# Zeroing the slot rows in eight shares, loading half of the expert weights inside the tile loop, and layer-norm moments in three groups

## The chip, the cores and the metric

The kernel runs on one core of one Trainium2 chip. The metric is the device time of one execution, in microseconds (us). The time before is 1831.16 us, the median of three runs (1820.9, 1831.16 and 1831.56). The page and the trace come from one more execution, taken by the hardware profiler.

## The reference

A two-layer block works on `x` of 64 x 32 tokens with 256 features (2048 rows), and a context of 64 x 257 x 256. All arithmetic is in float32.

```
x = x + L0_xattn(layernorm(x), ctx)   # 16 heads, causal
x = x + L0_attn(layernorm(x))         # 16 heads, rotary, causal
x = x + L0_ffn(layernorm(x))          # 32 experts, top 1
x = x + L1_xattn(layernorm(x), ctx)   # 16 heads of 64, 257 context rows per batch
x = x + L1_attn(layernorm(x))         # softmax over axis 1
x = x + L1_ffn(layernorm(x))          # 8 experts, top 2

# L1_ffn
probs = softmax(x @ gate_w.T); topw, sel = top_k(probs, 2); topw /= sum(topw)
gate, up = split(x @ gate_up_w[e].T)             # 256 -> 2 x 1024
out += topw[e] * ((up * gelu(gate)) @ down_w[e].T)   # 1024 -> 256, for the two experts of a row
```

The change concerns the last line, `L1_ffn`, and where the work that prepares it is placed.

## The kernel before, in words

The program is a sequence of blocks. Within a block the engines run their own instruction streams and meet through semaphores; a block ends when all engines have ended it, and the next starts after that. The blocks of layer 1 are:

- `cross_attention` ("L1x"): eight passes of 256 rows (`XPASSES`), each with eight batches (`XB`). The first and the last pass are written out, the six between are a loop. For each batch SP issues three loads in one queue: `ctx_t` (L1292, one buffer), `ctx` (L1296) and `ctx_last_rows` (L1300, two buffers each). ScalarE casts `ctx_t` to a rounded copy (L1608), GpSimd makes the remainder (L1650), and then SP may load the next `ctx_t`. That cast stands in ScalarE's one stream, ahead of the copy of the mixed context out of PSUM (L1586).
- `small_attentions` for L1 ("L1a", tiles named `L_`): four passes of 512 rows (`CH`), software-pipelined, written out without a loop. TensorE's part is a long run of small matmuls (L437 of 32 x 32, L455 of 64 x 32). SP first loads the weights (L342), then runs `SlotTables.begin`: seven small tables, then a wait for a buffer of zeros that GpSimd has set (L772), then one DMA that writes 20,800 KB of zeros over the whole DRAM tensor `x_slots` (L1717), then one for 128 rows of `out`. After that it stores finished rows of `x` to `out` (L358).
- the router block of `routed_ffn1` ("L1fr"): SP issues the weights of experts 0 to 6 (L1750, L1751; 2048 and 1024 KB each). VectorE takes the moments of the 16 row tiles in two groups (4 and 12), GpSimd turns them into reciprocal deviations, ScalarE normalises `x` in place, TensorE turns it and forms the router's logits, VectorE picks two experts for each row and computes slots. GpSimd scatters the rows into `x_slots` with 32 indirect DMAs (L1997) and waits for all of them. The temporaries of this block stand in the place of the weights of expert 7.
- the tile block ("L1fe"): 39 tiles of 128 slots, each of one expert. The first eight tiles are written out, the rest are a loop. SP loads the rows of a tile from `x_slots` (L2048, two buffers) in one queue with everything else it issues; after tile 1 it loads expert 7. TensorE does, for a tile t: gate and up (L2071), then the transposes of the hidden values of tile t-1 (L2081), then the turn of the rows of tile t+1 (L2061), then the down product of tile t-1 (L2094). GpSimd adds each tile to `out` with an accumulating indirect DMA (L2142).

## Time and profile before

| | |
|---|---|
| median of the runs | 1831.16 us |
| the profiled execution | 1827.62 us |
| its span, first to last instruction | 1825.8 us |
| mean granted TensorE clock | 0.926 of full |
| TensorE matmul busy | 1556.2 us, 85% of the span |
| VectorE, ScalarE, GpSimd busy | 51%, 41%, 33% |
| moved by DMA | 148.91 MB, mean 82 GB/s |

The span is cut by the page into 40 slices of 45.6 us. The cross attention of layer 1 fills slices 9 to 24 (about 410 to 1136 us), the self attention of layer 1 slices 25 to 27, the router block slices 28 and 29 (1271 to 1339 us), and the tile block the rest. A timeline row gives the start in us, the length in us, the engine, the line, the operation, the tiles (output, arrow, inputs), the count, and in brackets how long the engine had been idle before and what ended that.

### The profile page before, as it was taken

How to read it: one execution, taken by the hardware profiler on the slowest of the kernel's cores; microseconds unless marked ns; L12 is line 12 of the kernel's file. 1: busy time of each engine (PE TensorE's matmuls, PEld its weight loads, DVE VectorE, ACT ScalarE, POOL GpSimd, SP SyncE). 2: the span in 40 equal slices, each digit the busy share in tenths (PEclk: the TensorE clock that was granted, in tenths of full speed). 3: DMA queues.
4: the chain of work that ended last, by engine and by line, in shares of the span. 5: the costliest groups of instructions: out<-in, count | busy, mean ns of one | idle time of the engine just before them, and what ended most of it. 6: DMA issues, size and time to landing. Idle time of an engine off the chain costs nothing. (4 is left out here: it accounts for less than half of the span.)

```text
span 1825.8 us, 35955 instructions
## 1 busy us (share of the span) xinstructions
PE 1556.2 (85%) x12206; PEld 1146.3 (63%) x12207; DVE 939.9 (51%) x2566; ACT 753.6 (41%) x1668; POOL 602.5 (33%) x589
## 2 busy tenths in 40 slices
PE   6998751857999999999999997885559999999997
PEld 3665541746878787888888886454426555555554
DVE  2678733445767676666757574476512222222222
ACT  4665320335666666666666664542211111111111
POOL 3567413553515242424333332443611111111111
PEclk9999955888999999999999999897579999999999
DMA  4000075742303121212122221941951111111111
GB/s 126 26 3 3 2 175 189 238 147 68 93 30 88 34 81 43 73 43 72 49 66 57 58 60 32 342 166 69 402 214 24 21 23 23 21 23 20 23 23 12
DMA packets 118825, 148.91 MB, mean 82 GB/s; under 512 B 18754, under 2 KB 106947, under 8 KB 116675
## 3 DMA queue, kind: packets, MB, share of 16 engines
q1 hardware_dynamic: 108498, 129.74, 23.0%
q0 software_dynamic: 10224, 17.78, 4.3%
q8 instruction: 67, 1.10, 0.3%
q14 instruction: 36, 0.29, 0.0%
HBM read 99.88 MB, written 47.61 MB: 81 GB/s over the span
## 5 line engine op out<-in xcount | busy, mean ns | idle before, releaser
L1309 PE MATMUL L1x_pS<-L1x_ctx_t_parts,L1x_queries_to_context 128*128 128x258 f32 x1536 | 212.3, 288 | 13.2 <-DVE L1x_probs L1542 12.2
L1309 PEld LDWEIGHTS L1x_pS<-L1x_ctx_t_parts,L1x_queries_to_context 128*128 128x128 f32 x1536 | 197.6, 191 | 19.3 <-DVE L1x_probs L1542 8.5
L1309 PE MATMUL L1x_pM<-L1x_qt_parts,L1x_ctx_parts 128*128 128x512 f32 x768 | 196.5, 404 | 14.1 <-DVE L1x_qt_parts L1531 12.6
L1650 POOL TENSOR_TENSOR L1x_ctx_t_parts<-L1x_ctx_t,L1x_ctx_t_parts 128x514 fp32r<-128x514 f32 x64 | 76.7, 1199 | 389.1 <-ACT L1x_ctx_t_parts L1608 389.1
L2142 POOL DMA_INDIRECT out<-L1fe_y,L1fe_rows x39 | 60.7, 1556 | 427.8 <-DVE L1fe_y L2190 416.9
L2124 ACT ACTIVATE all_x<-L1fe_pG 128x512 f32<-128x512 f32 x78 | 46.6, 597 | 336.5 <-PE L1fe_pG L2071 336.5
L1309 PEld LDWEIGHTS L1x_pM<-L1x_qt_parts,L1x_ctx_parts 128*128 128x128 f32 x768 | 140.2, 188 | 54.5 <-DVE L1x_qt_parts L1531 17.5
L1621 ACT ACTIVATE L1x_pS<-L1x_pS,L1x_neg_max 128x257 f32<-128x257 f32 x256 | 114.8, 449 | 100.8 <-DVE L1x_neg_max L1524 94.9
L2094 PE MATMUL L1fe_pY<-L1f_w_experts,all_x 128*128 x624 | 144.9, 385 | 9.3 <-ACT all_x L2132 9.2
L2071 PE MATMUL L1fe_pG<-L1f_w_experts,all_x 128*128 x312 | 148.6, 599 | 1.2 <-DVE all_x L2152 1.2
L2071 PE MATMUL L1fe_pU<-L1f_w_experts,all_x 128*128 x312 | 149.2, 601 | 0.1
L2183 DVE COPY all_x<-L1fe_pH 128x512 f32<-128x512 f32 x39 | 26.9, 691 | 226.1 <-PE L1fe_pH L2081 226.1
L2094 PEld LDWEIGHTS L1fe_pY<-L1f_w_experts,all_x 128*128 128x128 f32 x624 | 115.3, 190 | 32.5 <-issue 18.3
L1531 DVE TENSOR_TENSOR L1x_qt_parts<-L1x_pA,L1x_qt_parts 128x512 fp32r<-128x512 f32 x128 | 87.1, 686 | 72.6 <-ACT L1x_qt_parts L1580 72.6
L1524 DVE TENSOR_REDUCE L1x_neg_max<-L1x_pS 128x1 f32<-128x257 f32 x256 | 105.9, 418 | 27.1 <-PE L1x_pS L1309 27.1
L1542 DVE TENSOR_SCALAR L1x_probs<-L1x_pS,L1x_recips 128x256 f32<-128x256 f32 x256 | 112.1, 480 | 5.2 <-DVE L1x_recips L1538 0.3
L2071 PEld LDWEIGHTS L1fe_pU<-L1f_w_experts,all_x 128*128 128x128 f32 x312 | 57.4, 191 | 80.3 <-issue 79.5
L1641 POOL TENSOR_TENSOR L1x_ctx_parts<-L1x_ctx,L1x_ctx_parts 128x512 fp32r<-128x512 f32 x64 | 81.8, 1278 | 51.7 <-ACT L1x_ctx_parts L1614 51.7
L2071 PEld LDWEIGHTS L1fe_pG<-L1f_w_experts,all_x 128*128 128x128 f32 x312 | 59.6, 192 | 60.3 <-issue 58.4
L722 POOL TENSOR_TENSOR L_s<-L_s,L_mx 128x512 f32<-128x512 f32 x48 | 53.2, 1124 | 119.8 <-DVE L_mx L584 119.5
L1482 DVE SCALAR_TENSOR_TENSOR L1x_queries_to_context<-L1x_pS,L1x_queries_to_context 128x256 fp32r<-128x256 f32 x160 | 56.9, 414 | 62.9 <-ACT L1x_queries_to_context L1566 61.9
L1657 POOL TENSOR_TENSOR L1x_ctx<-L1x_ctx,L1x_ctx_last_rows 128x512 f32<-128x512 f32 x64 | 82.7, 1292 | 0.0
(255 smaller groups left out, 2924.2 us busy)
## 6 DMA issues: line engine op xcount, KB each, us to landing
x_slots<-L_zeros SPq DMA_DIRECT2D x1, 20800.0 KB, 56.0
L1x_ctx_t<-in_ctxT SPq DMA_DIRECT2D x64, 257.0 KB
L1x_ctx<-in_ctx SPq DMA_DIRECT2D x64, 256.0 KB
L1f_w_experts<-in_ffn_gu SPq DMA_DIRECT2D x8, 2048.0 KB, 15.1
L1x_ctx_last_rows<-in_ctx_last SPq DMA_DIRECT2D x64, 128.0 KB, 3.1
L1f_w_experts<-in_ffn_d SPq DMA_DIRECT2D x8, 1024.0 KB, 15.2
x_slots<-L0fr_zeros SPq DMA_DIRECT2D x1, 6168.0 KB, 28.3
L0fe_xs<-x_slots SPq DMA_DIRECT2D x24, 257.0 KB, 4.4
```

The costliest lines, as they stand in the source:

```text
L1309: mm = nc.tensor.matmul(out, lhs(x), rhs(y), start=(first and n == 0), stop=(last and n == len(PARTS) - 1))
L1482: ins = nc.vector.scalar_tensor_tensor(out=Gr[:, 1, m, :, h * L:(h + 1) * L], in0=src, scalar=XD ** -0.5, in1=Gr[:, 0, m, :, h * L:(h + 1) ...
L1524: nc.vector.tensor_reduce(NM[:, i, t:t + 1], pS[t][:, 0:SK], AX.X, ALU.max, negate=True).then_inc(s_nm, 1)
L1531: nc.vector.tensor_tensor(PTr[:, 1, k, :], pA[k][:, :], PTr[:, 0, k, :].bitcast(F32), ALU.subtract).then_inc(s_plo, 1)
L1542: nc.vector.tensor_scalar(PRv[:, i, t, :], pS[t][:, 0:KT * P], RC[:, i, t:t + 1], None, ALU.mult).then_inc(s_p, 1)
L1621: nc.scalar.activation(pS[t][:, 0:SK], pS[t][:, 0:SK], ACT.Exp, bias=NM[:, i, t:t + 1], accum_out=SM[:, i, t:t + 1]).then_inc(s_e, 1)
L1641: nc.gpsimd.tensor_tensor(CXr[:, i, 1], CX[:, i, :, :], CXr[:, i, 0].bitcast(F32), ALU.subtract).then_inc(s_cxl, 1)
L1650: nc.gpsimd.tensor_tensor(CTr[:, i, 1, :, 0:SK], CT[:, :, :], CTr[:, i, 0, :, 0:SK].bitcast(F32), ALU.subtract).then_inc(s_ctl, 1)
L1657: nc.gpsimd.tensor_tensor(CX[:, i, :, :], CX[:, i, :, :], CL[:, i, :].unsqueeze(1).to_broadcast([P, KT, D]), ALU.subtract).then_inc(s_cxd, 1)
L2071: mm = nc.tensor.matmul(bank[n][:, :], XST[:, i, k, :], W[:, bass.ds(e * WE + (k * 2 * F1 + off + n * 512), 512)], start=(k == 0), stop=(k ...
L2094: mm = nc.tensor.matmul(pY[:, :], HT[:, f, :], W[:, bass.ds(e * WE + (GU + f * D), D)], start=(f == 0), stop=(f == FT1 - 1))
L2142: pool.indirect_dma_start(out, bass.IndirectOffsetOnAxis(ap=ID[:, t:t + 1], axis=0), Y[:, t % 2, :], None, bounds_check=P + TOK - 1, oob_i ...
```

## The change

The zeroing of `x_slots` leaves the self attention. It becomes eight DMAs of an eighth each (2600 KB), one in each pass of the cross attention, after the three loads of batch 4. Their source is a DRAM tensor of zeros, an input of the program, instead of a buffer in SBUF. The router block loads experts 0 to 3 instead of 0 to 6, and the tile block loads experts 4 to 7, after tile 1, where it loaded expert 7. The moments are taken in groups of 4, 4 and 8 tiles. `SlotTables` is allocated before the cross attention. The calls of ScalarE are written differently in the router block, in the same order.

```diff
--- before.py
+++ after.py
@@ -280,7 +280,6 @@
         SM = sb("sm", [P, TPC, NX])
         RC = sb("rc", [P, TPC, NX])
         OT = sb("o_t", [P, KT, CH])
-        ZR = sb("zeros", [P, 4 * XE1]) if slots is not None else None
         ln = layer_norm_buffers(a)
         ln["mhalf"] = g["mhalf"]
         s = layer_norm_semaphores(a, g)
@@ -352,7 +351,7 @@
                                 sp.wait_ge(s_vp, c * TPC)
                                 sp.dma_start(CT[:, :, :], src[:, :, c * CH:(c + 1) * CH]).then_inc(s_ct, 16)
                     if slots is not None:
-                        slots.begin(sp, ZR)
+                        slots.begin(sp)
                         for c, (dst, rows_of_x) in enumerate(slots.stores):
                             sp.wait_ge(s_x, (c + 1) * TPC)
                             sp.dma_start(dst, rows_of_x).then_inc(slots.x_stored[c], 16)
@@ -768,8 +767,6 @@
                     if n is not None:
                         add_bias(n)
 
-                if slots is not None:
-                    nc.gpsimd.memset(ZR[:, :], 0.0).then_inc(slots.made, 1)
                 layer_norm_pool(nc, pool, 0, s, ln)
                 layer_norm_shift_pool(nc, pool, 0, s, ln)
                 add_bias(Pass(layers[0], 0))
@@ -1215,7 +1212,7 @@
         self.wk_src = dram["L1x_k"].rearrange("(k p) n -> p k n", p=P)
 
 
-def cross_attention(nc, tag, X, g, dram, w):
+def cross_attention(nc, tag, X, g, dram, w, slots):
 
 
 
@@ -1298,6 +1295,8 @@
                         wait(sp, s_cxd, gb - 1)
                         row = dram["ctx_last"][bass.ds(gb, 1), :].partition_broadcast(P).rearrange("q a n -> q (a n)")
                         sp.dma_start(CL[:, b % 2, :], row).then_inc(s_cl[b % 2], 16)
+                        if b == XB // 2:
+                            slots.zero_share(sp, c)
 
                 passes(sp, body)
 
@@ -1696,7 +1695,10 @@
         self.base = a.sb("first_row", [P, NE1])
         self.tile_no = a.sb("tile_no", [P, SLOT_TILES])
         self.partition_no = a.sb("partition_no", [P, 1])
-        self.loaded, self.made, self.zeroed = a.sem("tables_loaded"), a.sem("zeros_made"), a.sem("slots_zeroed")
+        self.loaded, self.zeroed = a.sem("tables_loaded"), a.sem("slots_zeroed")
+        self.zeros = dram["zero_rows"]
+        self.shares = self.xs.rearrange("(c p r) d -> c p (r d)", c=XPASSES, p=P)
+        self.all_zeroed = 16 * (XPASSES + 1)
         self.x_stored = [a.sem(f"x_stored{c}") for c in range(PASSES)]
         self.loads = [(self.router[:, :, :], dram["ffn1_rT"].rearrange("(k p) n -> p k n", p=P)),
                       (self.before[:, :], dram["before"]), (self.iota[:, :], dram["iota32"][:, 0:NE1]),
@@ -1709,14 +1711,15 @@
         self.stores = [(out[P + c * CH:P + (c + 1) * CH, :].rearrange("(t p) d -> p t d", p=P),
                         XP[:, c * TPC:(c + 1) * TPC, 0:D]) for c in range(PASSES)]
 
-    def begin(self, sp, zeros):
+    def zero_share(self, sp, c):
+
+        sp.dma_start(self.shares[bass.ds(c, 1)].rearrange("a p n -> (a p) n"), self.zeros).then_inc(self.zeroed, 16)
+
+    def begin(self, sp):
 
         for dst, src in self.loads:
             sp.dma_start(dst, src).then_inc(self.loaded, 16)
-        sp.wait_ge(self.made, 1)
-        sp.dma_start(self.xs.rearrange("(t p r) d -> p t (r d)", p=P, r=4),
-                     zeros[:, :].unsqueeze(1).to_broadcast([P, VT_TILES // 4, 4 * XE1])).then_inc(self.zeroed, 16)
-        sp.dma_start(self.out[0:P, :], zeros[:, 0:D]).then_inc(self.zeroed, 16)
+        sp.dma_start(self.out[0:P, :], self.zeros[:, 0:D]).then_inc(self.zeroed, 16)
 
 
 def routed_ffn1(nc, tag, XP, g, dram, out, pre):
@@ -1801,7 +1804,7 @@
             with nc.Block() as block:
                 @block.sync
                 def _(sp):
-                    for e in range(NE1 - 1):
+                    for e in range(NE1 // 2):
                         load_expert(sp, e)
 
                 @block.tensor
@@ -1911,16 +1914,18 @@
                         nc.vector.tensor_copy(POS[:, :, own(c)], PF[:, :, own(c)]).then_inc(s_pos, 1)
 
                     moments(0, TPC)
+                    moments(TPC, 2 * TPC)
                     nc.vector.memset(ONE[:, :], 1.0)
                     nc.vector.memset(TB[:, 0:1], 0.0)
                     shift(1, 0, TPC)
-                    moments(TPC, TILES)
+                    shift(2, TPC, 2 * TPC)
+                    moments(2 * TPC, TILES)
                     for t in range(1, TILES):
                         ins = nc.vector.memset(TH[:, t:t + 1], float(t * P))
                     step(ins)
                     dve.wait_ge(pre.loaded, pre.all_loaded)
                     step(nc.vector.tensor_copy(CP[:, 0, :], pre.base[:, :]))
-                    shift(2, TPC, TILES)
+                    shift(3, 2 * TPC, TILES)
                     for c in range(PASSES):
                         route(c)
                         weights(c)
@@ -1950,7 +1955,7 @@
                 def _(act):
                     def norm(c):
 
-                        act.wait_ge(s_nb, 1 if c == 0 else 2)
+                        act.wait_ge(s_nb, min(c + 1, 3))
                         act.wait_ge(pre.x_stored[c], 16)
                         for t in range(c * TPC, c * TPC + TPC):
                             nc.scalar.activation(X[:, t, :], X[:, t, :], ACT.Identity, bias=NB[:, t:t + 1],
@@ -1966,11 +1971,15 @@
                         act.wait_ge(s_df, c + 1)
                         nc.scalar.activation(EX[:, own(c)], DF[:, own(c)], ACT.Exp).then_inc(s_ex, 1)
 
-                    for c in range(PASSES):
+                    norm(0)
+                    across(0)
+                    norm(1)
+                    across(1)
+                    exps(0)
+                    for c in range(2, PASSES):
                         norm(c)
                         across(c)
-                        if c > 0:
-                            exps(c - 1)
+                        exps(c - 1)
                     exps(PASSES - 1)
 
                 @block.gpsimd
@@ -1987,8 +1996,9 @@
                     nc.gpsimd.memset(MHALF[:, :], -0.5).then_inc(s_c, 1)
                     pool.wait_ge(s_c, 2)
                     rstd(0, TPC, TPC, 1)
-                    rstd(TPC, TILES, TILES, 2)
-                    pool.wait_ge(pre.zeroed, 32)
+                    rstd(TPC, 2 * TPC, 2 * TPC, 2)
+                    rstd(2 * TPC, TILES, TILES, 3)
+                    pool.wait_ge(pre.zeroed, pre.all_zeroed)
                     for c in range(PASSES):
                         pool.wait_ge(s_wt, c + 1)
                         pool.wait_ge(s_pos, c + 1)
@@ -2049,7 +2059,11 @@
                                      .rearrange("p a d -> p (a d)")).then_inc(s_xs[i], 16)
 
 
-                    tiles(sp, step, lambda t: None, lambda: load_expert(sp, NE1 - 1))
+                    def late_experts():
+                        for e in range(NE1 // 2, NE1):
+                            load_expert(sp, e)
+
+                    tiles(sp, step, lambda t: None, late_experts)
 
                 @block.tensor
                 def _(pe):
@@ -2232,11 +2246,11 @@
         small_attentions(nc, "L0", X, g, dram, False,
                          [Layer("L0x", 0, True, False, dram["ctx_head"]), Layer("L0a", PASSES, True, True, None)],
                          x_rest=(X[:, TPC:TILES, :], x[:, TPC:TILES, :]))
+        slots = SlotTables(nc, Scope(nc, ctx, "L1s"), XP, dram, out)
         with ExitStack() as ctx2:
             w = CrossWeights(Scope(nc, ctx2, "L1w"), dram)
             routed_ffn0(nc, "L0f", X, g, dram, w)
-            cross_attention(nc, "L1x", X, g, dram, w)
-        slots = SlotTables(nc, Scope(nc, ctx, "L1s"), XP, dram, out)
+            cross_attention(nc, "L1x", X, g, dram, w, slots)
         small_attentions(nc, "L1", X, g, dram, True, [Layer("L1a", 0, False, False, None)], slots=slots)
         routed_ffn1(nc, "L1f", XP, g, dram, out, slots)
 
@@ -2264,6 +2278,7 @@
     arr["ffn1_d"] = f["L1_ffn_down_w"].transpose(0, 2, 1)
     arr["tile_no"] = np.arange(SLOT_TILES, dtype=np.float32)[None, :]
     arr["row_no1"] = (P + np.arange(TILES)[None, :] * P + np.arange(P)[:, None]).astype(np.float32)
+    arr["zero_rows"] = np.zeros((P, VT_TILES // XPASSES * XE1), np.float32)
     arr["first_row"] = np.tile((np.arange(NE1) * TOK).astype(np.float32), (P, 1))
     arr["partition_no"] = np.arange(P, dtype=np.float32)[:, None]
     arr["before"] = np.triu(np.ones((P, P), np.float32), 1)
```

The order of the instructions at three places. First SP in a pass of the cross attention, around batch 4. The names are those of the loads above.

```order
L1300 DMA L1x_ctx_last_rows<-in_ctx_last 128x256
L1292 DMA L1x_ctx_t<-in_ctxT 128x2x257
L1296 DMA L1x_ctx<-in_ctx 128x2x256
L1300 DMA L1x_ctx_last_rows<-in_ctx_last 128x256
L1292 DMA L1x_ctx_t<-in_ctxT 128x2x257
```

And with the change:

```order
L1297 DMA L1x_ctx_last_rows<-in_ctx_last 128x256
L1289 DMA L1x_ctx_t<-in_ctxT 128x2x257
L1293 DMA L1x_ctx<-in_ctx 128x2x256
L1297 DMA L1x_ctx_last_rows<-in_ctx_last 128x256
L1716 DMA x_slots<-in_zero_rows 64x10400
L1289 DMA L1x_ctx_t<-in_ctxT 128x2x257
```

A DMA of 64 pieces of 10400 floats now stands between the loads of batch 4 and the `ctx_t` of batch 5.

Second SP at the start of the tile block, before (each load of a tile is preceded by a register load of its number):

```order
L2047 TENSOR_LOAD L1f_tile_rows
L2047 ISA x2
L2048 ISA
L2048 DMA all_x<-x_slots 128x260
L1750 DMA L1f_w_experts<-in_ffn_gu 128x2x2048
L1751 DMA L1f_w_experts<-in_ffn_d 128x8x256
L2047 TENSOR_LOAD L1f_tile_rows
L2047 ISA x2
L2048 ISA
L2048 DMA all_x<-x_slots 128x260
```

And with the change, where the pair of expert loads stands four times in a row between the load of tile 1 and that of tile 2:

```order
L2058 DMA all_x<-x_slots 128x260
L1753 DMA L1f_w_experts<-in_ffn_gu 128x2x2048
L1754 DMA L1f_w_experts<-in_ffn_d 128x8x256
L1753 DMA L1f_w_experts<-in_ffn_gu 128x2x2048
L1754 DMA L1f_w_experts<-in_ffn_d 128x8x256
L1753 DMA L1f_w_experts<-in_ffn_gu 128x2x2048
L1754 DMA L1f_w_experts<-in_ffn_d 128x8x256
L1753 DMA L1f_w_experts<-in_ffn_gu 128x2x2048
L1754 DMA L1f_w_experts<-in_ffn_d 128x8x256
L2057 TENSOR_LOAD L1f_tile_rows
L2057 ISA x2
L2058 ISA
```

Third VectorE at the start of the router block, before (BN_STATS and BN_AGGR are the moments, SCALAR_TENSOR_TENSOR the shift of the layer norm):

```order
L1854 BN_STATS L1f_w_experts<-all_x 128x6 x4
L1858 BN_AGGR L1f_w_experts<-L1f_w_experts 128x2 x4
L1862 SCALAR_TENSOR_TENSOR L1f_w_experts<-L1f_w_experts 128x4
L1854 BN_STATS L1f_w_experts<-all_x 128x6 x12
L1858 BN_AGGR L1f_w_experts<-L1f_w_experts 128x2 x12
L1862 SCALAR_TENSOR_TENSOR L1f_w_experts<-L1f_w_experts 128x12
L1868 COPY L1f_w_experts<-L1fr_pL 128x32
```

And with the change:

```order
L1857 BN_STATS L1f_w_experts<-all_x 128x6 x4
L1861 BN_AGGR L1f_w_experts<-L1f_w_experts 128x2 x4
L1865 SCALAR_TENSOR_TENSOR L1f_w_experts<-L1f_w_experts 128x4 x2
L1857 BN_STATS L1f_w_experts<-all_x 128x6 x8
L1861 BN_AGGR L1f_w_experts<-L1f_w_experts 128x2 x8
L1865 SCALAR_TENSOR_TENSOR L1f_w_experts<-L1f_w_experts 128x8
L1871 COPY L1f_w_experts<-L1fr_pL 128x32
```

The moments of the second four tiles now stand ahead of both shifts of four, and the copy of the first logits stays behind the last shift.

## Rows read from the trace of the kernel before

**Rows 1.** The page: DMA share by slice, in tenths.

```profile
DMA  4000075742303121212122221941951111111111
```

**Rows 2.** Stretches: start:end length, busy us (count) by engine, clock, DMA share, GB/s.

```profile
1166.35:1201.70 35.35, 26.01 (x444) 17.32 (x442) 22.55 (x42) 15.81 (x28) 18.16 (x19) 0.82 1.02 391
1201.70:1224.36 22.66, 20.94 (x441) 14.31 (x440) 17.75 (x36) 13.30 (x25) 12.04 (x15) 1.00 0.15 53
1271.00:1338.00 67.00, 25.63 (x112) 22.85 (x112) 28.32 (x205) 12.87 (x28) 34.89 (x38) 0.50 1.03 395
```

**Rows 3.** Timeline of TensorE in the first of these stretches.

```profile
1178.73 1.01 PE L437 MATMUL L_psR<-L_probs_t,L_v 32*32 32x64 f32 x64 [2.33 <-DVE L_probs_t L510]
...
1195.13 1.94 PE L455 MATMUL L_psS<-L_k_of_heads,L_q_t 64*32 64x128 f32 x58 [5.33 <-issue]
1196.99 4.87 PE L394 MATMUL L_psR<-L_L1a_wo,L_o_t 128*128 128x256 f32 x16
```

**Rows 4.** Timeline of TensorE in the second stretch.

```profile
1211.45 0.84 PE L437 MATMUL L_psR<-L_probs_t,L_v 32*32 32x64 f32 x64 [1.02 <-DVE L_probs_t L510]
...
1220.81 3.72 PE L394 MATMUL L_psR<-L_L1a_wo,L_o_t 128*128 128x256 f32 x16 [0.30 <-DVE L_o_t L560]
```

**Rows 5.** Instruction queue, first stretch, then second: packets, MB, share of 16 engines.

```profile
q8 instruction: 4, 0.07, 0.6%
...
q8 instruction: 4, 0.07, 1.3%
```

**Rows 6.** Timeline from the first scatter to the first tiles.

```profile
1290.11 1.04 POOL L1997 DMA_INDIRECT x_slots<-all_x,L1f_slots  x1 [7.80 <-DVE L1f_slots L1911]
...
1329.62 0.96 POOL L1997 DMA_INDIRECT x_slots<-all_x,L1f_slots  x1 [0.30 <-issue]
...
1340.34 1.51 SPq L2048 DMA_DIRECT2D all_x<-x_slots  x2
1341.89 0.44 SPq L1750 DMA_DIRECT2D L1f_w_experts<-in_ffn_gu  x1
...
1342.54 0.69 PE L2061 MATMUL L1fe_pX<-all_ident,all_x 128*128 128x128 f32 x2 [35.82 <-DMA all_x<-x_slots]
...
1344.98 0.61 SPq L2048 DMA_DIRECT2D all_x<-x_slots  x1
```

**Rows 7.** Timeline: last scatter of the layer 0 router, next block's first load.

```profile
311.31 0.97 POOL L1012 DMA_INDIRECT x_slots<-L0f_xn,L0f_slots  x1 [0.30 <-issue]
316.21 2.93 SPq L1051 DMA_DIRECT2D L0fe_xs<-x_slots  x6
```

**Rows 8.** Timeline of the turn of tile 2; L2048 from 1335 to 1420, landing.

```profile
1362.44 0.38 PE L2061 MATMUL L1fe_pX<-all_ident,all_x 128*128 128x128 f32 x2
...
DMA to landing us min/median/max: 2.0/2.4/8.1
```

**Rows 9.** Stretches with a fall of the granted clock and with a cold start.

```profile
1250.00:1252.00 2.00, 0.00 (x0) 0.00 (x0) 2.00 (x3) 0.15 (x1) 1.27 (x1) 0.64 0.62 224
...
1342.00:1349.00 7.00, 5.85 (x8) 2.48 (x9) 0.92 (x5) 0.60 (x1) 0.00 (x0) 0.50 0.92 326
```

**Rows 10.** Timeline of one cross-attention pass: loads on SP, casts on ScalarE.

```profile
632.65 0.34 SPq L1300 DMA_DIRECT2D L1x_ctx_last_rows<-in_ctx_last  x1
636.89 0.37 SPq L1292 DMA_DIRECT2D L1x_ctx_t<-in_ctxT  x1
...
641.67 0.61 ACT L1608 CAST L1x_ctx_t_parts<-L1x_ctx_t 128x514 fp32r<-128x514 f32 x1
643.16 0.69 ACT L1586 ACTIVATE L1w_mixed_context<-L1x_pM,L1w_ctx_last_t 128x512 f32<-128x512 f32 x1 [0.88 <-PE L1x_pM L1309]
```

**Rows 11.** L1300, landing of its 64 loads.

```profile
DMA to landing us min/median/max: 2.9/3.1/4.1
```

**Rows 12.** DMA queue of the accumulating stores, 1360 to 1500.

```profile
q0 software_dynamic: 1584, 1.44, 9.1%
```

## The prediction, made before the changed kernel was run

> **What bounds the kernel now.** I read the page's slices first. They show three stretches in which the DMA engines are full in the second half: slice 25 (zeroing) and slices 28 and 29 (expert weights) [rows 1]. Then the stretches, to see what the engines do there. In the self attention TensorE issues the same work in two successive passes, 444 and 441 matmuls, once in 35.35 us under full DMA and once in 22.66 us with the DMA nearly idle [rows 2]. In the router block DMA moves 395 GB/s for 67 us, and TensorE is at half clock [rows 2]. The timeline of its end shows TensorE idle for 35.82 us before the first tile [rows 6]. After that TensorE is the bound, tile after tile, and nothing in the change makes that part shorter. So the change can win at the two places where DMA is full, and can lose where the moved DMAs land: in the cross attention and in the first tiles.
>
> **The zeroing leaves the self attention.** Of the 12.7 us between the two passes, part belongs to the stream of small matmuls. From its first L437 to the output projection L394 it takes 1178.73 to 1196.99, 18.3 us, against 1211.45 to 1220.81, 9.4 us [rows 3, 4], with one idle of 5.33 us that no engine ended, "issue" [rows 3]. L394 itself takes 4.87 against 3.72 us, at a clock that fell during that idle [rows 3, 4]. That is 8.9 + 1.2 = 10.1 us. The rest of the 12.7 lies before the first L437 and I leave it. The cause I read in the instruction queue: both stretches have 4 fetches, 16 KB each, and those of the first come over 35.35 us instead of 22.66 [rows 5]. A stream of small instructions waits for its next piece behind the zeros. Term: **-10.1 us**, bounds 0 (another cause) and -12.7 us. The Trainium skill, "Runtime: NRT & Kernel Launch", Instruction fetch mechanics, says the opposite of this reading: fetching is hidden, as the sequencer dispatches more slowly than the instruction memory is filled. By that rule the term would be 0; the 5.33 us row speaks against it here. The buffer of zeros, its memset and the wait on SP cost nothing before, as GpSimd did it while the moments were still being taken, so nothing is won there.
>
> **Router block, moments.** The second four tiles' moments now stand before the first shift and delay it, and the first logits are ready no earlier, but the second group's normalisation and so the first exponentials come somewhat sooner. I put the first scatter (now at 1290.11 [rows 6]) 0.3 us earlier: **-0.3 us**, bounds +0.5 and -1.
>
> **Router block, three experts fewer.** The 32 scatters are issued by GpSimd at a fixed pace, 39.5 us from the first to the last [rows 6], which does not change. What changes is the tail. From the issue of the last scatter to the next block's first load it takes 1329.62 to 1340.34 = 10.7 us under expert loads [rows 6], and 311.31 to 316.21 = 4.9 us in layer 0 where no load runs [rows 7]. Four experts are 12.6 MB, at 395 GB/s [rows 2] 32 us, over well before the last scatter. Term: **-5.8 us**, bounds -3 and -7.
>
> **Tile block, four experts between tile 1 and tile 2.** The rows of tile 2 are loaded behind them in the same queue. In the trace of before, expert 7 was issued at 1341.89, the load of tile 2 behind it at 1344.98 [rows 6], and it landed 8.1 us after its issue where such a load alone takes 2.0 [rows 8], so at 1353.1, 11.2 us after expert 7 began. Three experts more are 3 x 3.15 MB / 395 GB/s = 23.9 us. The load then lands 35.1 us after the first late expert is issued, which is 0.65 us before the first turn [rows 6]: 34.4 us after it. TensorE wants it for the turn of tile 2, at 1362.44, 19.9 us after the first turn at 1342.54 [rows 6, 8]. Before, it had 9 us in hand; now TensorE stands for **+14.5 us**, bounds +12 and +17. Behind that turn in its stream are the down product of tile 0 and everything else, so nothing covers it. Experts 4 to 7 themselves have landed by then. In an idle the granted clock falls: between 1250 and 1252, with no matmul at all, it was already at 0.64 [rows 9]. A cold start ran 7 us at 0.50 with 5.85 us busy [rows 9], half of which is lost: **+2.9 us**, bounds 0 and +4. The first tile pays such a start before and after the change.
>
> **Cross attention, eight shares.** A share is 2.66 MB. It is issued right behind the load of batch 4, at about 633.0 in the pass shown, and the `ctx_t` of batch 5 follows it in the queue, issued at 636.89 and wanted by ScalarE at 641.67 [rows 10]. A load lands about 3.1 us after issue [rows 11], so there are 1.7 us in hand. No row shows a copy from DRAM to DRAM, so its pace is bounded by the nearest ones. The zeros written from SBUF moved at 391 GB/s [rows 2], which makes 6.8 us. The accumulating stores, which also read DRAM before they write it, moved 1.44 MB in 9.1% of 140 us, 113 GB/s [rows 12], which makes 23.5 us. With the first value `ctx_t` lands at 633.0 + 2.4 + 6.8 + 0.7 = 642.9 (2.4 is a load's time without its transfer, 0.7 its transfer), 1.2 us late. ScalarE had 0.88 us idle before its next step [rows 10], which takes up most of it: 0.35 us a pass, **+2.8 us** in all. With the last value it is 17.9 us late less 0.88, 17.0 us a pass, +136 us. I take the first, as it is the same bytes in large pieces to the same tensor, while the other row has 1 KB pieces and an addition; both remain for the range and the rivals.
>
> **Sum** against the profiled execution: 1827.6 - 10.1 - 0.3 - 5.8 + 14.5 + 2.9 + 2.8 = **1832 us**. The profiled execution is 3.5 us under the median of the runs shown (1831.2), so this says no change.
>
> **Rivals.**
>
> *Slower: the copy shares one path for reading and writing.* If each DMA engine carries its bytes twice, the pace is half of 391 GB/s, a share takes 13.6 us, and `ctx_t` lands at 649.7, 8.0 us late; less 0.88 that is 7.1 us in each of eight passes, 57 us. ScalarE holds the mixed context's copy and TensorE waits for it. The time is 1832 - 2.8 + 57 = **1886 us**. It decides once a share takes over about 6.5 us, and reaches a loss of 1% at about 9 us. For it: no row shows a copy that reads and writes DRAM at full pace. Against it: reads and writes each run at the DMA engines' full share. Chance 0.30. The Trainium skill, "DMA: Bandwidth & Descriptors", Latency and other measured facts, gives 214 GB/s as the full rate of copies between DRAM tensors; an estimate from that figure is 12.4 us a share and about 1877 us. Its page "HBM Reference", Specifications, says instead that a core streaming alone is bounded by its 16 DMA engines, which would leave the sum as it is. No row of this trace has such a copy.
>
> *The tile load is not held up.* If the load of tile 2 overtakes the experts, +14.5 and +2.9 go: **1814 us**, and 1812 with the whole 12.7 us of the self attention. Against it is the landing of 8.1 us [rows 8]. Chance 0.12.
>
> *The self attention stays as long as it is.* If the two passes differ for another reason than the zeros, -10.1 goes: **1842 us**. Chance 0.08.
>
> *The copy is as slow as the accumulating stores*: **1965 us** (1832 - 2.8 + 136). Chance 0.05.
>
> **How the numbers follow.** The forecast has 0.43, and 0.02 is left for what I do not see. The predicted time is that of the forecast, 1832 us. The range reaches down to the case of no wait in the tile block with its upper bound and up to the half-pace copy: 1811 to 1888. About 1% (18 us, under 1813 or over 1849) is what a measurement of this kernel can tell from no change. Faster by over 1%: about half of the second rival, 0.06. Within 1%: forecast 0.43, the other half 0.06, the third rival 0.08, together 0.57. Slower: 0.30 + 0.05 + 0.02 = 0.37. The forecast's own range, with the bounds of its terms, is 1824 to 1841.
>
> **What would show it.** In the profile of the changed kernel: the two passes of the self attention of equal length, about 22.7 us, without an idle put down to issue of several us; the last scatter's landing near 2.6 us instead of 6.2, and the first tile about 6 us earlier after the last scatter; a wait of TensorE's turn for the load of tile 2 of 12 to 17 us, with the clock at 0.50 behind it; and eight times a late L1608 cast in the cross attention, by 1 us for the forecast and by 8 us for the first rival. The cross attention's length settles that: unchanged within 5 us, or 50 us longer. The prediction is wrong if the share is slow or hits instruction fetches in the two written-out passes, or if the load of tile 2 does not wait.

## The result: the changed kernel is 1.8% slower

The changed kernel takes 1858.8 us, the median of six runs (1856.61 to 1866.05). The kernel before takes 1830.12 us in the six runs beside them and ahead of them (1820.9 to 1831.71). The ratio, an estimate over all runs, is 1.0182, with a 95% interval of 1.0153 to 1.0211; the two medians alone give 28.7 us, or 1.0157. The forecast was 1832 us, no change. The time is above the forecast's own bounds (1824 to 1841), lies between the forecast and the first rival (1886), and is more than the 1% away that the prediction took for the smallest clear change.

The profiled execution of the changed kernel took 1866.05 us, its span is 1864.1. It is the longest of the six. The page's rows of the TensorE clock and the DMA engines, to be read against [rows 1]:

```profile
PEclk9999955878999999999999999897569999999999
DMA  4000075742323232322223231101871111111110
```

The full slice 25 of the zeroing has gone, and the cross attention, slices 9 to 24, mostly has 2 and 3 where it had 1 and 2. The fullest slices are now 28 and 29.

I cut both spans at the same events: the first `ctx_t` load of the cross attention, the first weight load of the self attention, the first expert load of the router block, its last scatter, and the turn of tile 0.

| Stretch | before, us | after, us | difference | forecast |
|---|---|---|---|---|
| layer 0, up to the first `ctx_t` load (same code) | 410.0 | 415.4 | +5.4 | 0 |
| cross attention | 726.7 | 754.3 | **+27.6** | +2.8 |
| self attention | 134.6 | 129.5 | **-5.1** | -10.1 |
| router block to its last scatter | 58.3 | 57.3 | -1.0 | -0.3 |
| last scatter to the turn of tile 0 | 12.9 | 9.4 | -3.5 | -5.8 |
| turn of tile 0 to the end | 483.3 | 498.2 | **+14.9** | +17.4 |

Layer 0 is the same in both. Over all the kernels below, those with the shares among them, it ends between 405.3 and 413.8 us, so I put the +5.4 down to this execution and not to the change. Without it the difference of the two traces is 32.9 us, where that of the medians is 28.7.

**Cross attention.** The line that casts `ctx_t` on ScalarE, after, with what it stood for:

```profile
L1607 ACT CAST L1x_ctx_t_parts<-L1x_ctx_t x64: 603/611/627, 418.8 to 1131.7; 128x514 fp32r<-128x514 f32 x64
its engine sat idle before it (us, times) until:
  DMA L1x_ctx_t<-in_ctxT: 29.8, 8
```

Eight of 64 casts waited, one a pass, 3.7 us each in the mean. The same line before waited for no load. The timeline of one pass, loads and shares on SP and the casts, answers to [rows 10]:

```profile
551.54 0.37 SPq L1293 DMA_DIRECT2D L1x_ctx<-in_ctx  x1
552.10 0.35 SPq L1297 DMA_DIRECT2D L1x_ctx_last_rows<-in_ctx_last  x1
552.63 0.58 SPq L1716 DMA_DIRECT2D x_slots<-in_zero_rows  x1
...
556.34 0.38 SPq L1289 DMA_DIRECT2D L1x_ctx_t<-in_ctxT  x1
...
564.72 0.62 ACT L1607 CAST L1x_ctx_t_parts<-L1x_ctx_t 128x514 fp32r<-128x514 f32 x1 [3.51 <-DMA L1x_ctx_t<-in_ctxT]
...
568.61 4.62 PE L1308 MATMUL L1x_pM<-L1x_qt_parts,L1x_ctx_parts 128*128 128x512 f32 x12 [2.40 <-DVE L1x_qt_parts L1530]
...
573.36 0.69 ACT L1585 ACTIVATE L1w_mixed_context<-L1x_pM,L1w_ctx_last_t 128x512 f32<-128x512 f32 x1 [2.43 <-PE L1x_pM L1308]
```

The context is usable 12.1 us after the share's issue (552.63 to 564.72). The forecast had 9.9. TensorE stands for 2.40 us, and then the granted clock falls. Stretches behind the wait (length; busy of PE, PEld, DVE, ACT, POOL; clock, DMA share, GB/s):

```profile
565.00:568.00 3.00, 1.21 (x11) 1.01 (x9) 0.13 (x1) 3.00 (x9) 2.57 (x3) 1.00 0.15 17
568.00:569.00 1.00, 0.39 (x1) 0.36 (x2) 1.00 (x3) 0.40 (x2) 0.93 (x2) 0.90 0.74 226
569.00:572.00 3.00, 3.00 (x8) 2.30 (x7) 2.93 (x9) 1.56 (x5) 2.02 (x2) 0.50 0.45 137
```

It is 0.50, the lower of its two levels (1.2 GHz), for 3 us of full work, which loses 1.5 us. ScalarE's next L1585 then waits 2.43 us for TensorE (last row of the timeline). The same place in the kernel before, in the pass of [rows 10]:

```profile
645.08 0.45 ACT L1621 ACTIVATE L1x_pS<-L1x_pS,L1x_neg_max 128x257 f32<-128x257 f32 x1 [0.73 <-DVE L1x_neg_max L1524]
647.36 3.07 PE L1309 MATMUL L1x_pM<-L1x_qt_parts,L1x_ctx_parts 128*128 128x512 f32 x12 [0.59 <-DVE L1x_qt_parts L1531]
```

TensorE stood for 0.59 us there already, so the late cast adds 1.8 us of standing. The product behind it takes 4.62 us instead of 3.07, which is 1.5 us for the clock. From the product ahead of this one to the one behind it, it is 17.59 us (559.40 to 576.99) where it was 14.31 (639.96 to 654.27): 3.3 us more in this pass.

**Self attention.** The two passes, to be read against [rows 2]:

```profile
1199.04:1226.71 27.67, 24.40 (x444) 16.34 (x442) 20.51 (x39) 14.65 (x27) 15.99 (x18) 0.85 0.01 2
1226.71:1252.05 25.34, 22.30 (x441) 15.12 (x440) 19.36 (x39) 14.29 (x27) 14.21 (x17) 0.93 0.07 23
```

The first is 7.7 us shorter than before, the second 2.7 us longer. In neither does TensorE have an idle like the 5.33 us of [rows 3]. At the same place in its stream, behind the same 70 matmuls of the line and ahead of the same 58, the first pass has this:

```profile
1222.12 1.10 PE L454 MATMUL L_psS<-L_k_of_heads,L_q_t 64*32 64x128 f32 x58 [0.23 <-issue]
```

**Tile block.** Timeline of SP and TensorE, against [rows 6] and [rows 8]:

```profile
1365.29 0.43 SPq L1753 DMA_DIRECT2D L1f_w_experts<-in_ffn_gu  x1
...
1365.88 0.69 PE L2075 MATMUL L1fe_pX<-all_ident,all_x 128*128 128x128 f32 x2 [31.86 <-DMA all_x<-x_slots]
...
1384.53 1.63 SPq L1754 DMA_DIRECT2D L1f_w_experts<-in_ffn_d  x1
1386.97 7.58 SPq L2058 DMA_DIRECT2D all_x<-x_slots  x2
1400.77 0.69 PE L2075 MATMUL L1fe_pX<-all_ident,all_x 128*128 128x128 f32 x2 [15.80 <-DMA all_x<-x_slots]
```

The turn of tile 2 comes 34.9 us after the first. The forecast was 34.4, and before it was 19.9. The turn of tile 3 comes 13.8 us behind that of tile 2, where it was 11.8.

### The profile page after: what moved, and what is told of

Read it like the earlier page. It is cut to its first block and busy times, and to the rows that moved or that the text cites. A ratio compares the mean times of both kernels' runs of the same rounds, so it can differ in the third digit from the quotient of the medians.

```text
span 1864.1 us, 35979 instructions
## 1 busy us (share of the span) xinstructions
PE 1572.4 (84%) x12206; PEld 1159.4 (62%) x12207; DVE 942.1 (51%) x2568; ACT 752.9 (40%) x1668; POOL 600.7 (32%) x590
## 5 line engine op out<-in xcount | busy, mean ns | idle before, releaser
L1308 PE MATMUL L1x_pM<-L1x_qt_parts,L1x_ctx_parts 128*128 128x512 f32 x768 | 208.7, 424 | 30.1 <-DVE L1x_qt_parts L1530 29.2
L1308 PE MATMUL L1x_pS<-L1x_ctx_t_parts,L1x_queries_to_context 128*128 128x258 f32 x1536 | 212.2, 288 | 13.2 <-DVE L1x_probs L1541 12.2
L1308 PEld LDWEIGHTS L1x_pM<-L1x_qt_parts,L1x_ctx_parts 128*128 128x128 f32 x768 | 148.9, 200 | 73.5 <-DVE L1x_qt_parts L1530 28.3
## 6 DMA issues: line engine op xcount, KB each, us to landing
x_slots<-in_zero_rows SPq DMA_DIRECT2D x8, 2600.0 KB, 11.3
```

Of the source, the lines that this page charges most:

```text
L1308: mm = nc.tensor.matmul(out, lhs(x), rhs(y), start=(first and n == 0), stop=(last and n == len(PARTS) - 1))
```

## The experiments

All are timed against the kernel before on the same chip: e1 to e4 on one, e5 to e8 on a second, e9 to e11 on a third. The ratios are estimates over all runs and differ a little from the quotients of the medians. "Alone" means the kernel before with that one part.

| Kernel | median, us | before | ratio, 95% interval |
|---|---|---|---|
| e1 moments alone | 1821.25 | 1825.36 | 0.9978 (0.9958 to 0.9997) |
| e2 shares alone | 1849.35 | 1825.36 | 1.0132 (1.0097 to 1.0167) |
| e3 late experts alone | 1841.41 | 1825.36 | 1.0086 (1.0057 to 1.0115) |
| e4 changed kernel, share at batch 2 | 1833.94 | 1825.36 | 1.0045 (1.0028 to 1.0062) |
| e5 changed kernel, experts one a tile | 1844.78 | 1828.4 | 1.0101 (1.0065 to 1.0137) |
| e6 both repairs | 1817.98 | 1828.4 | 0.9946 (0.9932 to 0.9961) |
| e7 changed kernel, half shares | 1833.99 | 1828.4 | 1.0039 (1.0022 to 1.0055) |
| e8 DRAM zeros in the self attention | 1831.34 | 1828.4 | 1.0018 (1.0001 to 1.0034) |
| e9 shares at batch 2 alone | 1821.62 | 1827.04 | 0.9968 (0.9946 to 0.999) |
| e10 experts one a tile alone | 1821.44 | 1827.04 | 0.9976 (0.9957 to 0.9996) |
| e11 e6 without the moments | 1816.79 | 1827.04 | 0.9945 (0.9929 to 0.9962) |

### The three parts alone

**e1**, the moments: the change's lines with `moments(TPC, 2 * TPC)`, `shift(3, ...)`, `rstd(2 * TPC, ...)` and `min(c + 1, 3)`, nothing else.

> Only the moments in three groups; zeroing and expert loads as before. My theory: this part is worth next to nothing, the first scatter 0.3 to 1 us earlier and the 39.5 us of scatters as before, so -0.3 to -1 us against before. Rival: the three groups make the whole gain of the router block (the changed kernel reached the first tile 4.6 us earlier after the block's start), then -4 to -5 us.

Measured: 4.1 us less in the medians, with an interval of 0.5 to 7.7. The first scatter comes 17.87 us after the block's start, where it was 18.83: 0.96 us. In the trace another 3.2 us lie between the turn of tile 0 and the end (480.1 us for 483.3), in code that the change does not touch (last section). The times of e11 and e6 do not confirm them.

**e2**, the shares: the change's lines in `small_attentions`, `cross_attention` and `SlotTables`, with all experts up to 6 loaded ahead.

> Only the shares of the zeroing, behind the load of batch 4 of each cross-attention pass; all experts up to 6 load ahead, as before. My theory after the result: the cross attention is 25 to 28 us longer (3.1 to 3.5 us a pass), the self attention 5 us shorter, the rest unchanged: +20 to +23 us against before. Rival A: the length of the cross attention is run-to-run drift (layer 0, with the same code, was 5.4 us longer too): then -5 us. Rival B: the two passes of the self attention both stay at 22.7 us when the loads of the later block do not interfere: self attention -10, so +15 to +18 us.

Measured: +24.0 us. The cross attention took 753.2 us against 726.7 (+26.5), the self attention 130.2 against 134.6 (-4.4). The cost is there again, in another execution and without the other parts, so it is no drift, and the two passes of the self attention are not both at 22.7 us. Neither rival holds.

**e3**, the late experts:

```
-                    for e in range(NE1 - 1):
+                    for e in range(NE1 // 2):
...
+                    def late_experts():
+                        for e in range(NE1 // 2, NE1):
+                            load_expert(sp, e)
```

> Only the loads of experts 4 to 7 between tile 1 and tile 2; zeroing and moments as before. My theory: router block 3 to 4 us shorter at its tail, tile 2's turn 15 us later behind its own load: +11 to +12 us against before. Rival: the tail of the router block was long because of the zeros or the tile 2 wait is partly made up later in the loop: then under +5 us, or a tail of 10.7 us as before and +15 us.

Measured: +16.0 us in the medians (10 to 21), +11.6 in the profiled spans without layer 0. From the last scatter to the turn of tile 0 it took 9.2 us (12.9 before), and to the end 499.6 (483.3 before). So the block's gain and the stall both come from this part.

### The two repairs

**e4**, the share behind the load of batch 2:

```
-                        if b == XB // 2:
+                        if b == 2:
```

> The changed kernel with the share issued behind the load of batch 2 instead of batch 4, where the queue has nothing to deliver for longest in a pass. My theory: the cost of the shares is only that the context of the next batch stands behind one that it has no time for; with the share in the gap the cross attention comes back to 727 us, -25 us against the changed kernel, about 1832 us and within 0.3% of before. Rival: the shares cost because of the bytes themselves (TensorE or ScalarE slowed while the copy runs, instruction fetches of the loop behind it), wherever they stand: then at least 15 of the 27 us stay, 1848 us or more.

Measured: 1833.94 us. From the ratios (1.0182 - 1.0045) that is 25 us less than the changed kernel (20 from the medians, 27 in the cross attentions of the two traces). The cross attention takes 727.1 us. The same 21.3 MB move in it, and but for one cast of the 64, which waits 2.2 us for its context, their cost is gone. SP in one pass, the share and the next load behind it:

```profile
678.20 0.56 SPq L1716 DMA_DIRECT2D x_slots<-in_zero_rows  x1
714.57 0.39 SPq L1289 DMA_DIRECT2D L1x_ctx_t<-in_ctxT  x1
```

The queue has 36 us here for a transfer of 11.

**e7**, half the size, twice as often:

```
-                        if b == XB // 2:
-                            slots.zero_share(sp, c)
+                        if b in (3, 5):
+                            slots.zero_share(sp, c * 2 + b // 4)
...
```

> The changed kernel with sixteen half shares, behind the loads of batches 3 and 5 of each pass instead of one share behind batch 4; the same bytes in all. My theory: what counts is whether the context behind a share lands before ScalarE wants it. A share lands 11.3 us after its issue, the context behind it is 3.5 us late; half of it takes some 5 us less, so that the context is in time: the cross attention back to within 5 us of 727, about 1834 us. Rival: each transfer behind a context load costs, whatever its size: 27 us or more stay, 1859 us. Second rival: the cost goes by the bytes: 27 us stay as well.

Measured: 1833.99 us. The cross attention takes 724.5 us, and no cast waits for a load. The new places are nearly as tight as the old one: from the issue of a half share to the cast behind it there are 9.2 us (533.65 to 542.83) and 9.1 us (548.00 to 557.07), where a whole share at batch 4 had 8.6. So it is the length of the transfer that made the difference. The page's rows of the shares (count, KB each, median us to landing) in e4 and in e7:

```profile
x_slots<-in_zero_rows SPq DMA_DIRECT2D x8, 2600.0 KB, 11.0
```

```profile
x_slots<-in_zero_rows SPq DMA_DIRECT2D x16, 1300.0 KB, 7.8
```

Neither the bytes nor the number of transfers cost. What costs is one transfer so long, ahead of a load with no time in hand. In e4 the same length, 11.0 us, costs next to nothing, because the load behind batch 2 is issued only 36 us later.

**e5**, one expert behind the load of each of tiles 1 to 4:

```
-                    tiles(sp, step, lambda t: None, late_experts)
+                    tiles(sp, step, lambda t: None, {t: load_of(t + 3) for t in range(1, NE1 // 2 + 1)})
```

> The changed kernel with the late experts one at a time: expert 4 behind the load of tile 1, 5, 6 and 7 behind those of tiles 2, 3 and 4. My theory: the turn of tile 2 waited for its own load behind four experts in one queue; with one expert (8 us at 395 GB/s) ahead of each tile's load there are 9 us in hand and the wait goes: tile 2's turn 20 us after the first again, -15 us against the changed kernel, about 1844 us. Rival: the wait goes to another tile (an expert is late for its first tile, or each turn waits a little): the tile block stays at 498 us and nothing is won.

Measured: 1844.78 us. From the ratios that is 15 us less than the changed kernel (12 from the medians; from the turn of tile 0 to the end the traces have 480.3 us against 498.2, 17.9 less). TensorE's turns:

```profile
1361.36 0.69 PE L2074 MATMUL L1fe_pX<-all_ident,all_x 128*128 128x128 f32 x2 [31.82 <-DMA all_x<-x_slots]
...
1380.21 0.38 PE L2074 MATMUL L1fe_pX<-all_ident,all_x 128*128 128x128 f32 x2
1392.01 0.38 PE L2074 MATMUL L1fe_pX<-all_ident,all_x 128*128 128x128 f32 x2
```

Tile 2's turn comes 18.9 us after the first and waits for nothing, and the next follows as before.

**e6**, e4's and e5's edits together.

> The share behind the load of batch 2 and the late experts one at a time, both together. My theory: only the gains of the change are left: self attention -5, tail of the router block -3.5, moments -1 to -4: -9.5 to -12.5 us against before, ratio 0.993 to 0.995. Rival: the two repairs do not add up (a late expert then waits, or the gain of the self attention is only what the clock gives and takes): ratio 0.998 or more.

Measured: 1817.98 us, 10.4 less than before, ratio 0.9946. From the ratios it is 43 us less than the changed kernel, where e4 and e5 give 25 + 15 = 40. Within the intervals of these differences, some 6 to 8 us each, they add up.

### What the zeros cost in the self attention

**e8**: the eight copies from the DRAM zeros stand where the zeros from SBUF stood, none in the cross attention, and the rest is as before.

```
     def begin(self, sp):
...
+        for c in range(XPASSES):
+            self.zero_share(sp, c)
```

> The eight shares all issued in the self attention, in the place where the zeros stood before, but copied from a tensor of zeros in DRAM, so that they read no SBUF; experts as before. Theory A (my prediction's): the stream of small matmuls waited for its next instructions behind a full DMA queue, so the pass is 35 us long whatever the source of the zeros, about 1825 us. Theory B: the zeros' reads of SBUF took something from the engines: then the passes are as without zeros, 26 and 25 us, and the time is 5 us under before, about 1820 us. In both the pace of copies inside DRAM shows directly: 6.8 us a share at 391 GB/s is 54 us in all, half of that pace 109 us.

Measured: 1831.34 us. The first of the two passes in e8, columns as in [rows 2]:

```profile
1166.99:1202.20 35.21, 25.73 (x443) 17.22 (x441) 22.37 (x41) 15.84 (x28) 18.17 (x19) 0.83 1.00 327
```

and TensorE in it, beside [rows 3]:

```profile
1179.19 1.09 PE L436 MATMUL L_psR<-L_probs_t,L_v 32*32 32x64 f32 x64 [2.29 <-DVE L_probs_t L509]
...
1188.16 0.79 PE L436 MATMUL L_psR<-L_probs_t,L_v 32*32 32x64 f32 x56 [1.07 <-issue]
...
1195.77 1.94 PE L454 MATMUL L_psS<-L_k_of_heads,L_q_t 64*32 64x128 f32 x58 [5.60 <-issue]
```

The pass is 35.21 us (35.35 before), and the idle without a releaser is back, 5.60 us at the same instruction as the 5.33. The copies do not read SBUF, so the source of the zeros is not what counts. What both kernels share is full DMA engines and a DRAM that is written at full pace.

The place of the idle says more. The kernel before has this row too, beside that of the 5.33 us in [rows 3]:

```profile
1187.79 0.79 PE L437 MATMUL L_psR<-L_probs_t,L_v 32*32 32x64 f32 x56 [1.18 <-issue]
```

In both, TensorE stands behind 8 of the 64 matmuls of one line (1.18 and 1.07 us) and again behind 70 of the 128 of the other (5.33 and 5.60 us), 126 matmuls further on. In the changed kernel it stands at the second of these places too, for 0.23 us. So the place is fixed in TensorE's stream, as the end of a piece of instructions would be, and the length goes with the load on the DMA. That it is a fetch remains an inference, as no row names the fetch as what ended the idle. The row of the pass also gives the pace of a copy inside DRAM with the engines full: 327 GB/s, where the zeros from SBUF had 391. The kernel is 3 us slower than before: at that pace the copies last longer, and the next pass is 25.02 us instead of 22.66.

**e9**, shares at batch 2 alone.

> The kernel before with the zeroing alone moved, as shares behind the load of batch 2; experts and moments as before. My theory: what the zeroing costs in the self attention, 5 to 7 us in the traces so far, is all that changes: -5 to -7 us against before, the cross attention 727 us. Rival, my prediction's size: -10 us. Rival: e6 was faster for its moments and experts only: 0.

Measured: -5.4 us in the medians (ratio 0.9968, interval 0.9946 to 0.999), profiled -5.7. The self attention takes 127.0 us against 134.6, the cross attention 727.3. The two passes:

```profile
1167.56:1194.17 26.61, 23.52 (x443) 15.74 (x441) 20.59 (x38) 14.54 (x27) 15.79 (x18) 0.89 0.01 3
1194.17:1218.88 24.71, 21.20 (x441) 14.38 (x440) 19.92 (x41) 15.11 (x27) 14.96 (x17) 1.00 0.07 24
```

Read these against [rows 2]. DVE was busy for 22.55 and 17.75 us in the two passes before, together 40.3, and is for 20.59 + 19.92 = 40.5 now. POOL had 18.16 + 12.04 = 30.2 and has 15.79 + 14.96 = 30.8. The work is the same but it is divided otherwise. While TensorE stood in the first pass, DVE and POOL did part of the second one's work (42 and 36 instructions of DVE before, 38 and 41 now), so the 22.66 us that I took for a normal pass was a pass with a head start. A pass without zeros and without a head start takes some 25 to 26.6 us. The pair took 58.0 us and takes 51.3: 6.7 us.

**e10**, experts one a tile alone.

> The kernel before with the late experts alone, one at a time behind the loads of tiles 1 to 4; zeroing and moments as before. My theory: the last scatter lands 3.4 us sooner and no tile waits: -3 to -4 us against before. Rival, my prediction's size for the tail: -5.8 us. Rival: the stall only hides in the first tiles: 0 or more.

Measured: -5.6 us in the medians, with an interval of 0.7 to 7.9. From the last scatter to the first turn it takes 9.4 us against 12.9 (-3.5), and to the end 483.3 in both. The interval alone does not tell 3.5 from 5.8, but the trace does.

**e11**, e6 with the moments in two groups.

> Shares behind batch 2 and late experts one at a time, but moments in two groups as before. Beside e6, which differs in the three groups alone, this gives the worth of the moments a second time. My theory: 1 us (the trace shows the first scatter 0.96 us earlier), so -9 to -10 us against before. Rival: e1's median of -4 us is real: then this is 4 us slower than e6, -6 to -7 us against before.

Measured: -10.3 us, ratio 0.9945; e6 with the three groups has 0.9946. The two are equal to within about 4 us (intervals 0.9929 to 0.9962 and 0.9932 to 0.9961, on two chips), so a gain of 4 us from the moments is at the edge of what the times allow. The traces do differ: the first scatter comes 0.96 us earlier with three groups, and from the turn of tile 0 to the end e6 takes 480.3 us and e11 483.5. What the three groups are worth in all lies between 0 and some 4 us and is not settled. Only the 0.96 us has its cause in the change's own code, and it stands on the traces alone.

## Why the prediction was right or wrong

**The total.** No change was forecast, and the kernel became 1.6 to 1.8% slower. The time lies in the stated range only because that range was stretched up to the first rival at 1886 us; the forecast's own bounds ended at 1841, 18 us too low. The terms, as the stages of the traces have them:

**The cross attention: wrong by 25 us, and this is the miss.** The cause was the one forecast, `ctx_t` late behind the share in its queue once a pass. The term was mis-sized at three steps.

- *The share's pace.* I took 391 GB/s from the zeros written out of SBUF, 6.8 us. e8 shows 327 GB/s, which is 8.1 us a share. The Trainium skill, "DMA: Bandwidth & Descriptors", Latency and other measured facts, has 214 GB/s per direction as the full rate of copies of 128 x 16 KiB tiles between DRAM tensors; an estimate from it is 12.4 us a share. The larger contiguous copies of e8 ran faster than that, at 327 GB/s. The pace lies between my two cases, in the gap that I priced as one or the other.
- *What else is in the queue.* The share stands behind `ctx` and `ctx_last` of its own batch, 384 KB issued 0.5 and 1.1 us ahead of it, 1.0 us at 391 GB/s. I left them out. 8.1 + 1.0 + my 2.4 and 0.7 give 12.2 us, and the timeline has 12.1. The forecast had 9.9. The sum is an estimate: no row has the pace of a share in its place or the wait for the two loads by itself.
- *What the delay sets off.* The cast was 3.51 us late in the pass shown. By my rule the 0.88 us that ScalarE had idle come off, which leaves 2.6. But ScalarE had 0.73 us more of idle a little later (645.08 in the kernel before), and TensorE, which waits for ScalarE's copies of `L1x_qt_parts` through VectorE and not for the mixed context that I had named, stood only 1.8 us longer than before. Its idle then brought the clock to 0.50 for 3 us at full work, 1.5 us more. I had priced a cold clock in the tile block and not here. 1.8 + 1.5 = 3.3 us a pass, beside the 3.45 measured (27.6 / 8).

A forecast of 1.2 us late, of which 0.88 is absorbed, is a small difference of two larger numbers. 2 us more on the share made the term ten times as large. I did put the threshold in the text (a share over 6.5 us decides, 9 us is 1%), and then a chance of 0.30 on the wrong side of it, although the only two rows for a pace lay at 6.8 and 23.5 us.

**The self attention: right in cause, half in size.** Forecast -10.1, measured -5.1 in the changed kernel and -7.6 in e9. The cause, small matmuls waiting for their next instructions behind full DMA engines, is borne out as far as these runs go: e8 brings back the 35.2 us pass and the idle with another source of zeros, at the same place in the stream. By the Trainium skill, "Runtime: NRT & Kernel Launch", Instruction fetch mechanics, fetching is mostly hidden and the term would be 0. The idle without a releaser there, 5.33 and 5.60 us with the DMA full and 0.23 with it free, speaks against that. What no run separates is whether the fetches wait in the DMA engines or at DRAM, as both were loaded together. The step that failed is "the same work in two passes": I compared the matmul counts, 444 and 441, and not the DVE and POOL columns of the same rows, 22.55 against 17.75 and 18.16 against 12.04. Without zeros the pass gained 8.7 us (35.35 to 26.61), and the next lost 2.1 (22.66 to 24.71). Of the remaining 2.5 us between the changed kernel and e9, 1.7 lie in the two passes and go with the clock: 27.67 us at a mean of 0.85 against 26.61 at 0.89, and 25.34 at 0.93 against 24.71 at 1.00.

**Moments: right** in direction up to the first scatter, -0.95 against -0.3, inside its bounds of +0.5 to -1. What goes with the three groups in the tile block was not foreseen.

**The router's tail: right in kind, too large.** Forecast -5.8, measured -3.5. The stretch from the issue of the last scatter to the silence of the DMA engines, and from there to the next block's load, first in the changed kernel, then in layer 0 of the kernel before [rows 7]:

```profile
1356.48:1358.40 1.92, 0.00 (x0) 0.00 (x0) 0.00 (x0) 0.00 (x0) 0.96 (x1) 0.50 0.38 139
1358.40:1363.76 5.36, 0.00 (x0) 0.00 (x0) 0.00 (x0) 0.99 (x1) 0.00 (x0) 0.50 0.00 0
...
311.31:313.20 1.89, 0.00 (x0) 0.00 (x0) 0.00 (x0) 0.00 (x0) 0.96 (x1) 0.50 0.39 139
313.20:316.21 3.01, 0.00 (x0) 0.00 (x0) 0.00 (x0) 0.00 (x0) 0.00 (x0) 0.50 0.00 0
```

The landing is as forecast: the last scatter lands 2.5 us after its issue, as those of layer 0 do (2.6), where it took 6.2. That is 3.7 us. But from the silence of the engines to the next block's load it is 5.4 us here and 3.0 in layer 0. Before, 10.7 - 6.2 = 4.5 us lay behind the landing, and now 7.3 - 2.5 = 4.8. So this block's turn is over 2 us longer than the one in layer 0, with or without loads, and those 2 us were never the loads'. The step that failed is the price of one block's turn from another block.

**The tile block: right, and the agreement of its total is not.** Forecast +14.5 for the wait and +2.9 for the clock, together +17.4, against +14.9 for the whole block. The turn of tile 2 was forecast 34.4 us after the first and came after 34.9, which is +15.0. The clock behind it:

```profile
1400.77:1407.77 7.00, 6.92 (x21) 5.14 (x22) 1.67 (x7) 0.00 (x0) 0.00 (x0) 0.69 0.08 21
```

Of these 7 us TensorE worked 6.92 at a mean of 0.69, so 2.1 us are lost, and the turn of tile 3 comes 2.0 us later behind that of tile 2 than before. That makes +17.0. The other 2.1 us are taken off in the rest of the block, which is faster in every trace with three groups of moments (last section). e5, which has them too, takes 17.9 us less than the changed kernel in this block. It shows that the wait was the queue's order.

**The rivals.** None of them came: the half pace would have been 1886, the pace of the accumulating stores 1965, the tile load was held up, the self attention did get shorter. The first one's consequence is the one that decided, though, a context late enough for TensorE to stand. Its cause, one path for reading and writing at half the pace, did not show: e8 has 84% of the pace of the zeros. The forecast of "no change" was the sum of a true loss (+15) and a true gain (-9 to -12) plus a term whose sign was sure and whose size was not.

## What to carry to other kernels

A transfer that is added to a queue costs by what stands behind it: find, for each place where it could stand, how long the next load in that queue has before it is wanted, and put the transfer where that is longer than the transfer takes (batch 2 instead of 4: -25 us; one expert a tile instead of four at once: -15 us). Where it must stand in a tight place, halve it, as e7 did. And before one pass is taken as the normal length of another, compare the busy times of all engines in the two, as one that follows a stalled pass may have had its work done for it.

## What the runs showed that I had not expected

- A copy from DRAM to DRAM in large pieces ran at 327 GB/s with the DMA engines at a share of 1.00 (e8), 84% of the 391 GB/s of zeros written from SBUF, although it both reads and writes DRAM.
- The tile loop has two paces. In the kernel before, from the turn at 1457.6 on, every second tile takes 12.02 instead of 11.91 us and one of them 12.27, about 2 us from there to the end. This holds in all seven traces with moments in two groups (before, e2, e3, e8 to e11) and in none of the six with three (after, e1, e4 to e7), though the tile loop's own code is the same. The turn of tile 1 also follows that of tile 0 sooner in most traces with three groups (9.9 to 10.2 us against 11.1 to 11.3), but e7 (11.2) and e8 (9.7) are the other way round. In e1 the two make 3.2 us, most of the 4.1 of its medians. Their cause is open.
